# A graph kernel in four layers: the sums of an ended attention block are taken by VectorE, and the shifts are made on GpSimd

### What is the reference?

```python
conv = jnp.einsum('nd,hdf->hnf', x, kernels)            # 2 heads, 64 features
scores = elu(a_self[:, :, None] + a_neigh[:, None, :])
mask = jnp.exp(adj * NEG_BIG) * NEG_BIG
p = softmax(scores + mask[None, :, :], axis=-1)
out = jnp.einsum('hnm,hmf->hnf', p, conv)               # (4096, 128) after the transpose
...
x = _layernorm(x + attention(x, adj))
x = _layernorm(x + hypergraph(x, adj))                  # adj.T @ x over the column sums
x = _layernorm(x + aggregate(x, adj, w2))               # adj @ x
x = _layernorm(x + pair_norm(relu(...adj @ x...)))
```

### Which lines change?

VectorE takes the turned sums straight out of PSUM: a reciprocal of the denominators, then for each head a product in place in PSUM and an addition to `xn`. `take` on ScalarE and the tiles `att` and `den` are gone, and the three transposes and takes stand further apart. The layernorm's shift is made by GpSimd behind the root, from a negated mean that VectorE leaves with the variance; this holds in the attention and the two layers after it. The second cut is made in every fourth unit of the first block and in every sixteenth of the later ones, in place of every eighth. The second cast is issued when the last quarter of x has landed.

```diff
-    POWER_AT = 12
-    SUMS_AT, BACK_AT, TAKE_AT, FINISH_AT, STATS_AT, NORMALISE_AT, LOW_AT = 2, 2, 4, 8, 11, 16, 22
+    POWER_AT = 15
+    SUMS_AT, BACK_AT, TAKE_AT, STATS_AT, NORMALISE_AT, LOW_AT = 2, (2, 4, 7), (5, 7, 10), 13, 18, 24
...
-            return (0, 1) if n % EIGHTH == EIGHTH - 1 else (0,)
+            return (0, 1) if n % (4 if n < NT else 16) == 3 else (0,)
...
                 nc.gpsimd.tensor_tensor(rstd[:, own], var[:, own], minus_half[:, 0:1].broadcast_to([P, tiles]), ALU.pow
                                         ).then_inc(chain, 1)
+                pool.wait_ge(chain, count + 1)
+                pool.sem_inc(passed, 1)
+                nc.gpsimd.tensor_tensor(shift_n[:, own], minus_mean[:, own], rstd[:, own], ALU.mult
+                                        ).then_inc(chain, 1)
...
             cast(0)
+            pool.wait_ge(x_loaded[3], 16)
             cast(1)
...
-                    if 0 <= n - STOPS[g] - TAKE_AT < BACKS:
-                        take(g, n - STOPS[g] - TAKE_AT, BACK)
...
                 elif k == 2:
+                    nc.vector.tensor_scalar(minus_mean[:, own], mv[:, own, 0], -1.0, None, ALU.mult)
                     last = nc.vector.tensor_scalar(var[:, own], mv[:, own, 1], EPS, None, ALU.add)
-                elif k == POWER:
+                else:
                     return
-                else:
-                    last = nc.vector.scalar_tensor_tensor(out=shift_n[:, own], in0=mv[:, own, 0], scalar=-1.0,
-                                                          in1=rstd[:, own], op0=ALU.mult, op1=ALU.mult)
...
-            def finish(g, k):
-                nodes = xn[:, g * BT:(g + 1) * BT, :].rearrange("p t (h f) -> p t h f", h=HEADS)
-                if k == 0:
-                    dve.wait_ge(back_taken, BACKS * (g + 1))
-                    nc.vector.reciprocal(rden[:], den[:]).then_inc(added, 1)
-                    return
-                dve.wait_ge(added, 3 * g + k)
-                if k == 1:
-                    nc.vector.tensor_tensor(att[:], att[:], rden[:].unsqueeze(3).broadcast_to([P, BT, HEADS, F]),
-                                            ALU.mult).then_inc(added, 1)
-                else:
-                    nc.vector.tensor_tensor(nodes, nodes, att[:], ALU.add).then_inc(added, 1)
+            def finish(g, k, bank):
+                dve.wait_ge(back_made, BACKS * g + k + 1)
+                if k == 0:
+                    sums = ps[:, bank, :].rearrange("p (i h c x) -> p h c i x", i=GT, h=HEADS, c=ROUNDS)
+                    nc.vector.reciprocal(rden[:].rearrange("p h (c i) -> p h c i", c=ROUNDS), sums[:, :, :, :, 0]
+                                         ).then_inc(back_taken, 1)
+                    dve.wait_ge(back_taken, BACKS * g + 1)
+                    return
+                h = k - 1
+                sums = ps[:, bank, :].rearrange("p (i c f) -> p c i f", i=GT, c=ROUNDS)
+                nc.vector.tensor_tensor(sums, sums, rden[:, h, :].rearrange("p (c i) -> p c i", c=ROUNDS).unsqueeze(3)
+                                        .broadcast_to([P, ROUNDS, GT, F]), ALU.mult).then_inc(scaled, 1)
+                nodes = xn[:, g * BT:(g + 1) * BT, h * F:(h + 1) * F].rearrange("p (c i) f -> p c i f", c=ROUNDS)
+                dve.wait_ge(scaled, HEADS * g + k)
+                nc.vector.tensor_tensor(nodes, nodes, sums, ALU.add).then_inc(back_taken, 1)
```

More of the change, by code:

```diff
@@ L43, in build @@
     PIECES = HEADS * ROUNDS
-    EIGHTH = 8
     LT = 8
@@ L90, in build @@
         oT = sb("oT", [P, BACKS, GW])
-        att = sb("att", [P, BT, HEADS, F])
-        den = sb("den", [P, BT, HEADS])
         stream = sb("stream", [P, 2, NT, GW], fp8)
@@ L150, in build @@
         minus_half = sb("minus_half", [P, 1])
-        rden = sb("rden", [P, BT, HEADS])
+        minus_mean = sb("minus_mean", [P, 2 * LT])
+        rden = sb("rden", [P, HEADS, BT])
         deg = sb("deg", [P, 4, GT])
@@ L198, in build @@
         back_taken = sem("back_taken")
-        added = sem("added")
+        scaled = sem("scaled")
         att_chain = [sem(f"att_chain{g}") for g in range(NT // LT)]
@@ L236, in cuts @@
         def cuts(n):
-            return (0, 1) if n % EIGHTH == EIGHTH - 1 else (0,)
+            return (0, 1) if n % (4 if n < NT else 16) == 3 else (0,)
+        CUTS = [sum(len(cuts(k)) for k in range(n)) for n in range(UNITS)]
         def cuts_before(n):
-            return n + n // EIGHTH
+            return CUTS[n]
         def e_before(n, h=0):
@@ L502, in _ @@
                 for g in range(BLOCKS - 1):
-                    if 0 <= n - STOPS[g] - BACK_AT < BACKS:
-                        if g == 0 and n == STOPS[0] + BACK_AT:
+                    if n - STOPS[g] in BACK_AT:
+                        if g == 0 and n == STOPS[0] + BACK_AT[0]:
                             pe.wait_ge(eaT_ready, 1)
-                        back(g, n - STOPS[g] - BACK_AT, BACK)
+                        back(g, BACK_AT.index(n - STOPS[g]), BACK)
                 weigh(n)
@@ L659, in sums @@
                     nc.scalar.activation(oT[:, k, :], ps[:, 4 + k, :], ACT.Copy).then_inc(acc_copied, 1)
-            def take(g, k, bank):
-                act.wait_ge(back_made, BACKS * g + k + 1)
-                if k == 0:
[L666 to L671, removed]
-                    return
-                nc.scalar.activation(att[:, :, k - 1, :].rearrange("p (c i) f -> p c i f", c=ROUNDS),
-                                     ps[:, bank, :].rearrange("p (i c f) -> p c i f", i=GT, c=ROUNDS),
-                                     ACT.Copy).then_inc(back_taken, 1)
             def normalise(chain, steps, normed, nth, high, parts, t0, tiles, piece=None, at=0):
@@ L729, in _ @@
             sums(BLOCKS - 1)
-            for k in range(BACKS):
-                take(BLOCKS - 1, k, (BACK, 4, 5)[k])
             finish(BLOCKS - 1)
@@ L898, in norm_step @@
                 own = slice(at, at + tiles)
-                if k:
+                if 0 < k < POWER:
                     dve.wait_ge(chain, base + k)
@@ L925, in low_part, with att_norm @@
                                                op0=ALU.mult, op1=ALU.subtract).then_inc(ready, 1)
-            def finish(g, k):
-                nodes = xn[:, g * BT:(g + 1) * BT, :].rearrange("p t (h f) -> p t h f", h=HEADS)
+            def finish(g, k, bank):
[13 more added lines that the diff above has]
+                nc.vector.tensor_tensor(nodes, nodes, sums, ALU.add).then_inc(back_taken, 1)
+            def att_norm(g, k):
                 if k == 0:
                     dve.wait_ge(back_taken, BACKS * (g + 1))
-                    nc.vector.reciprocal(rden[:], den[:]).then_inc(added, 1)
-                    return
-                dve.wait_ge(added, 3 * g + k)
-                if k == 1:
-                    nc.vector.tensor_tensor(att[:], att[:], rden[:].unsqueeze(3).broadcast_to([P, BT, HEADS, F]),
-                                            ALU.mult).then_inc(added, 1)
-                else:
-                    nc.vector.tensor_tensor(nodes, nodes, att[:], ALU.add).then_inc(added, 1)
-            def att_norm(g, k):
-                if k == 0:
-                    dve.wait_ge(added, 3 * (g + 1))
                     if g >= 2:
@@ L958, in _ @@
                 for g in range(BLOCKS - 1):
-                    k = n - STOPS[g] - FINISH_AT
-                    if 0 <= k < 3:
-                        finish(g, k)
+                    if n - STOPS[g] in TAKE_AT:
+                        finish(g, TAKE_AT.index(n - STOPS[g]), BACK)
                     k = n - STOPS[g] - STATS_AT
@@ L966, in _ @@
                         finish_low(g)
-            for k in range(3):
-                finish(BLOCKS - 1, k)
+            for k in range(BACKS):
+                finish(BLOCKS - 1, k, (BACK, 4, 5)[k])
             for k in range(NORM):
```

### What does the profiler show before the change?

How to read it: one execution, slowest core, us unless ns; L and a number is a source line. 1 busy time by engine, 2 the same in 40 slices (tenths; PEclk the granted TensorE clock), 3 DMA queues, 4 the chain that set the end, 5 groups by cost and what they waited for, 6 DMA issues and landing times.

```text
span 899.2 us, 12326 instructions
## 1 busy us (share of the span) xinstructions
PE 785.9 (87%) x4582; PEld 344.2 (38%) x4582; DVE 553.6 (62%) x925; ACT 456.5 (51%) x651; POOL 462.5 (51%) x312
## 2 busy tenths in 40 slices
PE   6688889969889698797899999999999999999950
PEld 6111112212112111121113888885555555555530
DVE  4799997999999999989996353323112120010137
ACT  2788887769788687886975222121131221101024
POOL 1899999889999899988996000000000000000003
PEclk9799999979999999999899999999999999999985
DMA  9757989969889393440000254548576474764302
GB/s 165 78 68 129 102 92 112 127 110 132 88 169 94 71 114 51 108 127 1 0 1 12 72 160 146 175 106 187 94 153 129 111 169 93 141 141 102 86 0 93
DMA packets 249987, 92.40 MB, mean 103 GB/s; under 512 B 199312, under 2 KB 244048, under 8 KB 249936
## 3 DMA queue, kind: packets, MB, share of 16 engines
q1 hardware_dynamic: 236848, 74.75, 35.7%
q0 software_dynamic: 12672, 16.78, 20.4%
q10 hardware_dynamic: 416, 0.20, 0.1%
HBM read 89.59 MB, written 18.91 MB: 121 GB/s over the span
## 4 chain that ended last, share of the span: by engine, by line
PE 50%; DVE 24%; issue 9%; ACT 7%; POOL 7%; DMA 2%; POOLq 0%; SPq 0%; DVEq 0%; ACTq 0%
PE ps L567 25%; DVE xring L890 15%; PE ps L514 13%; POOL xring L380 5%; ACT ps L647 5%; DVE ps L883 5%; PE ps L474 5%; PE ps L482 3%; DMA xn<-in_x 2%; PE ps L588 2%; PE ps L589 2%; DVE shift_n L915 1%; PE ps L577 1%; PE ps L494 1%; POOL xring L412 1%
## 5 line engine op out<-in xcount | busy, mean ns | idle before, releaser
L380 POOL TENSOR_TENSOR xring<-xring,mring 128x512 f32<-128x512 f32 (+1 forms) x256 | 406.8, 1617 | 22.3 <-DVE xring L890 20.5
L647 ACT ACTIVATE ps<-ea_row,e_bias,sc 128x512 f32<-128x512 f32 (+1 forms) x400 | 340.2, 890 | 78.9 <-DVE xring L890 78.7
L890 DVE SCALAR_TENSOR_TENSOR xring<-ea_row,floor_r,ps 128x1024 f32<-128x1024 f32 x256 | 317.9, 1278 | 7.2 <-DVE ps L883 0.9
L474 PE MATMUL ps<-xring,convx 128*64 128x512 f32 x1024 | 260.3, 631 | 70.9 <-POOL xring L380 64.5
L474 PEld LDWEIGHTS ps<-xring,convx 128*64 128x64 f32 x1024 | 64.4, 140 | 257.0 <-POOL xring L380 149.3
L371 POOL TENSOR_TENSOR rstd<-var,minus_half 128x4 f32<-128x4 f32 (+1 forms) x20 | 22.7, 1137 | 239.6 <-DVE var L911 239.6
L482 PE MATMUL ps<-xring,eb 128*32 128x512 f32 x1024 | 139.9, 619 | 0.0
L514 PE MATMUL ps<-parts_a,stream 128*128 128x257 f16 x1024 | 114.1, 274 | 0.0
L567 PE MATMUL ps<-stream,ea_row 128*128 128x512 fp8e4 x512 | 113.0, 379 | 0.0
L567 PE MATMUL ps<-stream,parts_a 128*128 128x512 fp8e4 x512 | 113.0, 379 | 0.0
L761 ACT ACTIVATE xring<-ps 128x512 f32<-128x512 f32 x16 | 9.6, 597 | 197.6 <-PE ps L567 197.6
(11 more groups left out here) (103 smaller groups left out, 367.2 us busy)
## 6 DMA issues: line engine op xcount, KB each, us to landing
stream<-adj SPq DMA_DIRECT2D x7, 2048.0 KB, 9.1
adj<-in_adj POOLq DMA_DIRECT2D x10, 1024.0 KB, 17.3
adj<-in_adj POOLq DMA_DIRECT2D x10, 512.0 KB, 12.1
ea_row<-a_rows SPq DMA_DIRECT2D x6, 512.0 KB, 5.4
xn<-in_x SPq DMA_DIRECT2D x4, 512.0 KB, 9.1
out<-xn SPq DMA_DIRECT2D x8, 256.0 KB, 2.1
stream<-adj SPq DMA_DIRECT2D x1, 1536.0 KB, 6.4
adj<-in_adj POOLq DMA_DIRECT2D x4, 256.0 KB, 15.3
```

The source lines that it names most:

```text
L380: nc.gpsimd.tensor_tensor(rest, rest, mask_of(n, cols), ALU.mult).then_inc(p_made, 1)
L474: last = nc.tensor.matmul(ps[c * F:(c + 1) * F, 4 + h, :], convx[:, u, h, :], xring[:, n % XB, r * GW:(r + 1) * GW], start=u == 0, stop=u ...
L647: nc.scalar.activation(e_half(h)[:, c0:c1], ea_row[:, b % 2, h, c0:c1], ACT.Exp, bias=e_bias[:, h, u:u + 1], scale=sc[:, h, u:u + 1]).then ...
L890: nc.vector.scalar_tensor_tensor(out=xring[:, n % XB, h * BW:(h + 1) * BW], in0=ea_row[:, b % 2, h, :], scalar=floor_r[:, h, u:u + 1], in1 ...
```

### How fast was the old version?

| what | value |
| --- | --- |
| median of 3 runs | 900.51 us (899.7 to 901.37) |
| profiled execution: time, span | 901.05 us, 899.2 us |
| busy PE, DVE, ACT, POOL, whole span | 785.9, 553.6, 456.5, 462.5 us |
| 30 to 148 us (first block): busy PE, DVE, ACT, POOL | 99.27, 111.40, 95.56, 116.73 us |
| 380 to 492 us (last block): busy PE, DVE, ACT, POOL | 99.52, 102.22, 85.55, 99.28 us |
| 492 to 866 us (the later layers): busy PE | 371.32 us |
| GpSimd's masks (L380): busy, idle for VectorE's raw before them | 406.8 us, 20.5 us |

### What happened to the run time?

The kernel now needs 1.0% less time.

| | before | after |
| --- | --- | --- |
| median | 900.48 us | 891.35 us (890.30 to 891.96, 4 runs) |
| ratio, with its 95% interval | | 0.9897 (0.988 to 0.9914) |
| profiled execution: time, span | 901.05, 899.2 us | 891.19, 889.4 us |
| VectorE's last raw ends | 486.49 us | 475.69 us |
| GpSimd's last mask ends | 487.79 us | 478.58 us |

The whole gain lies in the attention; the later layers kept their time to 0.1 us. VectorE's groups by shape after the change, 28 to 500 us, which answer to the earlier trace rows (count | busy us, mean ns | idle before, releaser). The first line of the fence is the cut; the second is the low part, which is what a 16-bit copy of the normalised rows leaves over (`parts_a`, for the later layers); the last two are the new product and addition.

What follows compares the result with a forecast made beforehand. VectorE was taken to set the attention's pace until GpSimd meets it. Later blocks 10.5 us, first block 1, later cast 0.5: sum 12 us, of which 11 expected, giving 889.5 us, from 883 to 897.

Steps and rivals of the forecast that it cites:

- VectorE sets the pace in the attention: In the attention's later blocks GpSimd mostly waits for VectorE, idle 8.5 and 8.9 us of the second and third block's 116.
- ScalarE's lighter work is off the path and counts nothing: In the attention, ScalarE's saved work was taken to be off the path and given no share of the gain.
- The new operations on PSUM cost 0.69 us each: At block ends, four operations on 512 PSUM columns, priced like the masked cut at 0.69 us; 3.0 us with the reciprocal.
- The shift's 3.2 us a block go from VectorE: At the three block ends inside the loop, VectorE loses the eight-column shift_n, 3.20 us of the 6.7 us replaced.
- GpSimd can't follow, the two engines meet, 3.5 us a block: Later blocks: VectorE saves 5.1 us each, GpSimd takes on 3.3 of its 8.7 idle; gain 3.5 a block, 10.5 in all.
- The first block gains 1 us by four more cuts: First block: four more cuts cost VectorE 2.8 us and relieve GpSimd, there the fuller engine, of 4.4; 1 us gained.
- The later cast gains 0.5 us: At the start, delaying the second cast leaves the load of x, 15 us on the path, more bandwidth; 0.5 us gained.
- The taking of the sums out of PSUM: At block ends, a reciprocal and four PSUM operations (3.0 us) replace att's scaling (1.95), addition (1.28) and reciprocal (0.25).
- The strongest way to the other side, nine handoffs at 1.5 us,: VectorE and TensorE wait for each other over the turned sums, 1.5 us each beyond savings: 903 us; slower given 0.06.
- The later layers keep their time: The layers after the attention are TensorE's and were to keep their time, no gain or loss.

### Why was the prediction right in the sum, and wrong in several of its steps?

The forecast was 889.5 us, from 883 to 897, and the kernel took 891.35, 9.1 us less than before. The main cause is that VectorE, which sets the attention's pace, waits less for the exponentials that ScalarE makes: in the three later blocks it idled 9.2 us less (6.8 for 16.0). It had 2.0 us less of cuts and 2.1 less in taking the sums; against that stood 3.3 us more idle time in the first block, and 1 us more from its last raw to the start of the second layer. With the 0.65 us by which VectorE began earlier that makes 9.7 us, and the profiled spans differ by 9.8; but it isn't the forecast's sum. That the total came so near was luck: the fall of 9.2 us in idle time and a rise of 9.0 us in the low part (what a 16-bit copy of the normalised rows leaves over) were both missing from that sum, and they nearly cancel.

- *VectorE sets the pace in the attention.* Right. GpSimd waited 19.3 us for VectorE's results after the change, 20.5 before.
- *ScalarE's lighter work is off the path and counts nothing.* Wrong, and it is where the main cause lay. VectorE waited 12.6 us for ScalarE's exponentials before and 4.6 after. Of the 9.2 us less of idle time, 4.5 are gaps behind ScalarE's takes of the turned sums, which are gone; the new sharing alone brought these gaps to 1.8 in the old kernel, and with the takes put back after the change the idle time of the later blocks rose by 2.3. Another 3.0 stood at the first block's end, where ScalarE waited for the sums that it copies, as GpSimd was 7.9 us behind VectorE; now it is 2.7 behind, and VectorE stands for 0.53 us in place of 3.52. With the old sharing of the masks put back GpSimd was 7.9 us behind again, and VectorE stood for 3.57.
- *The new operations on PSUM cost 0.69 us each.* Right: 0.69.
- *The shift's 3.2 us a block go from VectorE.* Here the forecast failed. It had named the mechanism, GpSimd holding up VectorE's operations whose operands lie in SBUF, and had not applied it to the low part, which also reads two operands from SBUF and stayed. In VectorE's account the shift lost 8.9 us and the low part gained 9.0. With the shift alone put back on VectorE the kernel took 883.55 us, 7.8 less than with it on GpSimd; the shift cost 0.8 us a block, and the low part fell from a mean of 3.65 to 1.44 us. The Trainium skill (SBUF — State Buffer, section "Who interferes with whom") says that a VectorE instruction with two SBUF inputs contends with a GpSimd instruction that reads SBUF, and that one with at most one SBUF input, outside the 2-port modes, does not. The traces agree: the product from SBUF was stretched to 3.96 us in a block before, the one from PSUM took 0.69 each time.
- *What decides the wait.* It hangs on how far GpSimd is behind when the low part is issued. After the change, in the third and fourth block, GpSimd had 0.77 and 0.74 us left of its mask, and the low part waited for that one and for the next (3.95 and 3.92 us). With the second cuts moved so that one stands in the unit ahead, and the shift left on GpSimd, 0.29 and 0.26 us were left; the low part ran next (1.37 and 1.35 us), the following mask took 3.1 us for 2.1, and the time was 886.57 us. So it isn't the shift's own cost, 0.20 us on GpSimd. It is a real loss: after a wait of 5.52 us GpSimd stood idle for 3.16. In the second block, where GpSimd issues a cast, what decides was not settled: the low part took 5.04 us with the moved cut, and 1.62 with the shift back on VectorE, with a cast under way in both.
- *GpSimd can't follow, the two engines meet, 3.5 us a block.* The size was near the truth for the wrong reason: by GpSimd's last masks the later blocks took 3.2 us less on average. GpSimd's busy time was no limit: with the shift back on VectorE it waited 11.1 us for VectorE still, and the kernel was faster by 7.8. The shift, put at about 1 us on GpSimd, took 0.20. What the forecast laid to GpSimd was the low part's wait, and the fall in idle time made up for it.
- *The first block gains 1 us by four more cuts.* The cuts did relieve GpSimd: at the block's last unit it was 2.7 us behind VectorE where it had been 7.9. In the old kernel the new sharing alone ended GpSimd's first block 3.5 us sooner (138.58 for 142.10 us), but in the change, with the later cast, 0.3 us later. VectorE's gain came in the second block, where its idle time fell from 7.25 to 2.26 us; with the old sharing put back it was 5.61. In the old kernel the new sharing alone brought 2.2 us; VectorE idled 8.5 us less there, and the waits of three operations on SBUF operands took 6.7 back. Beside the other parts it brought nothing that the runs can tell: with the old sharing the kernel took 889.78 us, and the intervals overlap.
- *The later cast gains 0.5 us.* Wrong in sign. Without it the kernel took 887.85 us, 3.5 less. The load of x took 14.56 us without it and 14.34 with it, a difference within the spread of the runs; but the third cast waits for the masks of the second (4.1 us on GpSimd), so that GpSimd's first masks come 3.3 us later than before, and VectorE waits 4.4 us for a transpose that TensorE makes behind them.
- *The taking of the sums out of PSUM.* The forecast gave it 0.5 us a block by its operations alone; put back, it cost 5.2 us (896.60). VectorE's account grew by as much: 2.6 us in the operations, as the product from SBUF took 4.01 us in one block (1.57 and 1.42 in the others), 2.3 idle in the later blocks with ScalarE's copies in the way, and 0.3 in the cuts.
- *The strongest way to the other side, nine handoffs at 1.5 us,* did not come: in the blocks' course VectorE shows no wait for the turned sums.
- *The later layers keep their time.* Right, 407.8 us in both.

The parts put back one at a time don't add up to the 9.1 us: each moves how far GpSimd is behind, and with it what the others wait for. So no share of the gain is told for each part. The later place of GpSimd's root was tested in no run: before, GpSimd stood for VectorE's variance ahead of it, 4.9 us in three blocks, and after the change not at all.

### What carries over to other kernels?

Before an operation is moved off VectorE because GpSimd holds it up, list all the others that read two operands from SBUF; a later one may take the wait over, and the account of the whole engine shows it. Place such operations where GpSimd is least behind (here behind a unit with a lighter share for it), or let one operand come from PSUM. An engine that is less busy can still be on the path: ask for what it waits before it makes what the pacing engine needs. A transfer that is put off to make way for another should be followed to all that waits behind it: putting off one cast won at most some tenths of a microsecond on x, and cost 3.5.

### What did the runs show of the hardware that was not expected?

A VectorE operation of 1,024 columns with two SBUF operands was held not for the one GpSimd instruction under way, but over several that followed each other without a gap: 5.52 us in the change's second block, over the rest of a cast's issue and two masks; 6.46 us with the new sharing alone, over three masks. The Trainium skill (SBUF — State Buffer, "SBUF: two separate sides") says that the one that starts first has the pair for its whole instruction, and that the other blocks; here it was longer than an instruction, and the measurement decides. In other places the low part got through behind the one mask under way, in 1.3 to 1.5 us, and it was the next mask that was stretched, to about 3.1 us for 2.1. For eight columns it was less regular: the shift took from 0.17 to 6.90 us in the attention of these kernels, with GpSimd busy in most cases.
